# The expert stage in two halves, woven between two attention layers, and the first layer begun with half of the tokens

### What does this kernel compute?

```
x = x + tanh(g_xattn[0]) * L0_xattn(layernorm(x), ctx, Wq, Wk, Wv, Wo, q_norm, k_norm)
    # q = rms(x @ Wq); k = rms([ctx, x] @ Wk); v = [ctx, x] @ Wv; softmax(q k / sqrt(128)) v @ Wo
x = x + tanh(g_ffn[0]) * L0_ffn(layernorm(x))
    # s = softmax(x @ router + bias); w = top 8 of s, others 0; x * sum(w) + w @ expert_bias
x = x + tanh(g_xattn[1]) * L1_xattn(layernorm(x), ctx, mask, ...)
    # the same with keys and values of ctx only, plus a mask
x = x + tanh(g_ffn[1]) * L1_ffn(layernorm(x))
    # mxfp4(x) @ mxfp4(weight).T + bias, blocks of 32 with a power-of-two scale
```

### What was edited?

The expert stage is cut into two halves of four tiles. The first half's normalized rows, columns, logits and choice are done in the last slots of layer 0 (LAST, 6 to GROUPS, 1); the rest and the second half are put into the filling slots of layer 1 (group -1). The columns of layer 1's first half are made in its slot (-1, 4), those of the second half in (0, 0). The FFN weights are loaded, rounded and transposed one tile of 128 rows at a time in slots of layer 1's groups 0 and 7. Part of the expert stage's own addition (tiles 2 to 7) is scaled on ScalarE and added on GpSimd. The router bias is added by VectorE, and logits come by token at once. Layer 0 begins with the columns of four tiles and the context; the other four are made in its slots (-1, 3) to (-1, 5), their loads are issued behind the first weights, and two query sums go a slot later. The last output tile of layer 0 goes to s_bank0 instead of d_bank (`output_bank`). Several buffers are laid over xT and qT. The diff, cut; lines that begin with + or - are the change:

```diff
+        def values_last(g, s):
+            return at(g, s, 0, 2)
+        def sums_a_slot_late(g, s):
+            return at(g, s, -1, 5) or at(g, s, -1, 7)
...
-                if s == 1 or (s == 2 and filling(g)):
+                if s == 1:
                     for i in range(3):
                         piece(g + 1, i)
+                if s == 2 and filling(g):
+                    piece(g + 1, 0)
+                    context_load(sp)
+                    piece(g + 1, 1)
+                    token_loads(sp, 1)
+                    constant_loads(sp)
+                    piece(g + 1, 2)
                 if s == 2:
                     pieces_o(g)
...
+                if isinstance(g, int) and g * SLOTS + s >= UNITS - 3:
+                    i = g * SLOTS + s - (UNITS - 3)
+                    if i == 0:
+                        pool.wait_ge(L.kv_mm, KEY_TILES * GROUPS)
+                        pool.wait_ge(L.q_mm, UNITS)
+                    piece1(pool, layers[1], 0, i)
...
+                if at(g, s, -1, 2):
+                    pe.wait_ge(tr_lo, HT + NCT)
+                if at(g, s, -1, 4) or at(g, s, -1, 5):
+                    for i in range(2):
+                        pre_columns(pe, HT + 2 * (s - 4) + i)
+                if at(g, s, -1, 6):
+                    pe.wait_ge(tr_lo, TILES + NCT)
...
+                if at(g, s, GROUPS, 0):
+                    moe_router(pe, 0)
+                    moe_router(pe, 1)
...
+                if at(g, s, LAST, 7):
+                    for i in range(HT):
+                        moe_columns(pe, i)
+                if at(g, s, GROUPS, 0):
+                    moe_router(pe, 2)
+                    moe_router(pe, 3)
...
+                last = at(g, s, LAST, 7)
+                if last:
+                    inverse_sum(1)
+                    moe_normalize(dve, 0)
+                if at(g, s, GROUPS, 1):
+                    moe_largest(dve, 0)
...
+                if at(g, s, LAST, 6):
+                    stats(dve, 1, [0])
...
+                if at(g, s, -1, 3):
+                    moe_load(sp, 1)
+                for i in range(WT):
+                    if at(g, s, *W_LOAD[i]):
+                        wait(sp, w_quant, i)
+                        sp.dma_start(fwv[:, :], fw[i * P:(i + 1) * P, :]).then_inc(fw_in, 16)
...
+                if at(g, s, -1, 2):
+                    moe_own_add(pool, 0)
+                if at(g, s, -1, 4):
+                    norm_pool(pool, 2, [0])
+                if at(g, s, -1, 5):
+                    moe_own_add(pool, 1)
...
+                if at(g, s, -1, 2):
+                    moe_kept(pe, 0)
+                if at(g, s, -1, 4):
+                    for i in range(HT):
+                        moe_mix(pe, i)
+                    for i in range(HT, TILES):
+                        moe_columns(pe, i)
+                    for i in range(HT, TILES):
+                        moe_router(pe, i)
+                    for i in range(HT):
+                        pre1_columns(pe, i)
+                    pe.wait_ge(tr_lo, NCT + TILES + HT)
+                if at(g, s, -1, 5):
+                    moe_kept(pe, 1)
+                if at(g, s, -1, 6):
+                    for i in range(HT, TILES):
+                        moe_mix(pe, i)
...
+                if at(g, s, 0, 0):
+                    for i in range(HT, TILES):
+                        pre1_columns(pe, i)
+                    pe.wait_ge(tr_lo, NCT + 2 * TILES)
+                for i in range(WT):
+                    if at(g, s, *W_COLUMNS[i]):
+                        weight_columns(pe, i)
...
+                if at(g, s, -1, 2):
+                    moe_own_scaled(act, 0)
+                    moe_kept_copy(act, 0)
+                if at(g, s, -1, 4):
+                    for i in range(HT, TILES):
+                        moe_column_copy(act, i)
+                    moe_exp(act, 1)
+                    for i in range(HT):
+                        pre1_high(act, i)
+                if at(g, s, -1, 5):
+                    moe_kept_copy(act, 1)
+                    moe_own_scaled(act, 1)
+                if at(g, s, 0, 0):
...
+                if at(g, s, -1, 2):
+                    stats(dve, 1, [1])
+                    moe_own(dve, 0)
+                    moe_normalize(dve, 1)
+                if at(g, s, -1, 4):
+                    moe_mixed(dve, 0)
+                    stats(dve, 2, [0])
+                    moe_largest(dve, 1)
+                    pre1_columns_dve(dve, 0)
+                    moe_chosen(dve, 1)
+                if at(g, s, -1, 6):
+                    moe_mixed(dve, 1)
+                if at(g, s, -1, 7):
+                    stats(dve, 2, [1])
+                if at(g, s, 0, 0):
+                    pre1_columns_dve(dve, 1)
...
+        def pre_pe(pe):
+            pe.wait_ge(const_set, N_CONST)
+            for t in range(HT):
+                pre_columns(pe, t)
+            pe.wait_ge(c_in, 16 * NCT)
+            for t in range(NCT):
+                tr_pe(pe, HT + t, context_rows(t))
+        def pre_act(act):
+            for t in range(HT):
+                pre_high(act, t)
+            for t in range(NCT):
+                tr_act(act, HT + t, cols(cT, t)[0])
+        def pre_dve(dve):
+            stats(dve, 0, [0])
+            for t in range(HT + 2):
+                if t < HT:
+                    normalize(dve, 0, t, token_rows(t)).then_inc(xn_ready, 1)
                 if t >= 2:
-                    tr_dve(dve, NCT + l * TILES + t - 2, *cols(xT, t - 2))
+                    pre_low(dve, t - 2)
+            for t in range(NCT):
+                tr_dve(dve, HT + t, *cols(cT, t))
+            stats(dve, 0, [1])
...
+        def pre1_columns_dve(dve, h):
+            for i in range(HT + 2):
+                if i < HT:
+                    t = h * HT + i
+                    if t >= HT:
+                        dve.wait_ge(tr_mm, NCT + TILES + t - HT + 1)
+                    normalize(dve, 2, t, pre1_rows(t)).then_inc(xn_ready, 1)
+                if i >= 2:
+                    t = h * HT + i - 2
+                    hi, lo = cols(xT, t)
+                    dve.wait_ge(tr_hi, NCT + TILES + t + 1)
+                    dve.tensor_tensor(lo, pre1_bank[t][:, :].rearrange("p (c n) -> p c n", c=NC), hi.bitcast(F32),
+                                      ALU.subtract).then_inc(tr_lo, 1)
...
+        W_LOAD = [(-1, 6), (0, 3), (0, 7), (7, 2)]
+        W_ROUND = [((0, 1), (0, 2)), ((0, 4), (0, 5)), ((7, 0), (7, 1)), ((7, 3), (7, 4))]
+        W_COLUMNS = [(0, 4), (0, 7), (7, 3), (7, 6)]
+        w_bank = o_bank[1][:, 256:512].bitcast(BF16)
...
+        def weight_rounding(dve, i, part):
+            if part == 0:
+                largest, twice, inverse = [fwm[:, j, :] for j in range(3)]
+                dve.wait_ge(fw_in, (i + 1) * 16)
+                link(dve, dve.tensor_reduce(largest, row_blocks(fwv[:, :]), AX.X, ALU.max, apply_absolute_value=True))
+                link(dve, dve.tensor_scalar(largest, largest, LEAST, None, ALU.max))
+                dve.tensor_scalar(inverse.bitcast(U32), largest.bitcast(U32), EXP_MASK, EXP_MASK, ALU.bitwise_and,
+                                  ALU.bitwise_xor)
+                link(dve, dve.tensor_scalar(twice.bitcast(U32), largest.bitcast(U32), EXP_MASK, None,
+                                            ALU.bitwise_and))
+                dve.tensor_scalar(twice, twice, 0.5, None, ALU.mult).then_inc(w_unit, 1)
+            else:
+                dve.wait_ge(w_scaled, i + 1)
+                link(dve, dve.tensor_scalar(fwv[:, :], fwv[:, :], 3.0, -3.0, ALU.min, ALU.max))
+                link(dve, dve.tensor_scalar(fwa[:, :].bitcast(U32), fwv[:, :].bitcast(U32), EXP_MASK, None,
+                                            ALU.bitwise_and))
+                link(dve, dve.tensor_scalar(fwa[:, :], fwa[:, :], 0.5, ROUND, ALU.max, ALU.mult))
+                dve.tensor_tensor(fwv[:, :], fwv[:, :], fwa[:, :], ALU.add).then_inc(w_rounded, 1)
+        def weight_scaling(pool, i, part):
+            if part == 0:
+                pool.wait_ge(w_unit, i + 1)
+                pool.tensor_tensor(row_blocks(fwv[:, :]), row_blocks(fwv[:, :]), row_wide(2), ALU.mult)\
+                    .then_inc(w_scaled, 1)
+            else:
+                pool.wait_ge(w_rounded, i + 1)
+                pool.tensor_tensor(fwv[:, :], fwv[:, :], fwa[:, :], ALU.subtract).then_inc(w_step, 1)
+                pool.wait_ge(w_step, i + 1)
+                wait(pool, w_mm, i)
+                pool.tensor_tensor(row_blocks(fwb[:, :]), row_blocks(fwv[:, :]), row_wide(1), ALU.mult)\
+                    .then_inc(w_quant, 1)
+        def weight_columns(pe, i):
+            pe.wait_ge(w_quant, i + 1)
+            wait(pe, w_copied, i)
+            for c in range(NC):
+                mm = pe.transpose(w_bank[:, c * P:(c + 1) * P], fwb[:, c * P:(c + 1) * P], identb[:, :])
+            mm.then_inc(w_mm, 1)
+        def weight_copy(act, i):
```

(129 more changed lines are left out.)

381 lines of the change are left out of this document (165 added, 216 removed).

### What did one profiled run look like?

The page is one execution under the profiler, slowest core; times in us unless marked ns, Lnnn a source line. Parts: engine busy times, 40 slices in busy tenths (PEclk is TensorE's granted clock), DMA queues, the critical chain, the costliest instruction groups (busy, mean ns, idle before and its releaser), DMA issues.

```text
span 1486.7 us, 25975 instructions
## 1 busy us (share of the span) xinstructions
PE 1362.8 (92%) x7558; PEld 1147.8 (77%) x7560; DVE 981.8 (66%) x2389; ACT 851.0 (57%) x2233; POOL 864.2 (58%) x1042
## 2 busy tenths in 40 slices
PE   5789999999999999999999975689999999999836
PEld 4678888888888888888888752478888888888712
DVE  5256556566565665665665659757777777877886
ACT  3356565665565665665655532267767767767600
POOL 5476475475575674764854526256766766766333
PEclk9899999999999999999999996799999999999965
DMA  3011010010010110100100002011111111111001
GB/s 115 15 36 36 1 51 22 0 56 14 21 36 13 35 28 7 49 21 0 61 24 1 1 4 80 9 50 51 51 42 49 49 43 49 49 43 35 1 1 56
DMA packets 27381, 48.68 MB, mean 33 GB/s; under 512 B 3841, under 2 KB 3969, under 8 KB 27330
## 3 DMA queue, kind: packets, MB, share of 16 engines
q1 hardware_dynamic: 27330, 48.06, 10.3%
HBM read 45.95 MB, written 2.10 MB: 32 GB/s over the span
## 4 chain that ended last, share of the span: by engine, by line
PE 78%; DVE 10%; ACT 3%; issue 3%; POOL 1%; DMA 1%; DVEq 0%; SPq 0%; ACTq 0%; POOLq 0%
PE q_bank L277 9%; PE q_bank L279 9%; PE q_bank L278 9%; PE d_bank L277 6%; PE d_bank L279 6%; PE d_bank L278 6%; PE o_bank L277 4%; PE o_bank L279 4%; PE o_bank L278 4%; PE s_bank L895 3%; PE t_bank L484 3%; PE s_bank L277 2%; PE s_bank L279 2%; PE s_bank L278 2%; PE t_bank L318 2%
## 5 line engine op out<-in xcount | busy, mean ns | idle before, releaser
L427 POOL TENSOR_TENSOR probs<-probs,rs 128x512 f32<-128x512 f32 x128 | 133.2, 1041 | 212.3 <-DVE rs L716 212.3
L616 ACT ACTIVATE probs<-s_bank,nb,rq 128x320 f32<-128x320 f32 x256 | 156.5, 619 | 157.0 <-DVE nb L707 157.0
L277 PE MATMUL q_bank<-xT_lo,wq_hi 128*128 128x512 f32 x480 | 196.0, 408 | 4.7 <-DVE vc_lo L787 4.3
L279 PE MATMUL q_bank<-xT_hi,wq_hi 128*128 128x512 f32 x480 | 190.6, 397 | 0.0
L278 PE MATMUL q_bank<-xT_hi,wq_lo 128*128 128x512 f32 x480 | 190.5, 397 | 0.0
L293 POOL TENSOR_TENSOR rq<-rq_var,mhalf 128x8 f32<-128x8 f32 x64 | 105.6, 1651 | 96.4 <-DVE rq_var L326 96.3
L301 POOL TENSOR_TENSOR sq<-sq 128x512 f32<-128x512 f32 x64 | 82.6, 1291 | 126.7 <-ACT sq L309 126.6
L741 DVE TENSOR_TENSOR qT_lo<-q_bank,qT_hi 128x512 fp32r<-128x512 f32 x60 | 41.5, 691 | 166.4 <-ACT sq L309 166.4
L309 ACT ACTIVATE sq<-q_bank 64x512 f32<-64x512 f32 x240 | 142.2, 592 | 8.8 <-PE t_bank L318 6.0
L703 DVE TENSOR_REDUCE nmx<-s_bank 128x1 f32<-128x320 f32 x256 | 112.8, 482 | 2.0
L277 PEld LDWEIGHTS q_bank<-xT_lo,wq_hi 128*128 128x128 f32 x480 | 90.7, 189 | 28.1 <-DVE vc_lo L787 6.1
(11 more groups left out here) (284 smaller groups left out, 4267.8 us busy)
## 6 DMA issues: line engine op xcount, KB each, us to landing
raw_a<-in_wq SPq DMA_DIRECT2D x64, 256.0 KB, 2.7
raw_a<-in_wkv SPq DMA_DIRECT2D x32, 256.0 KB, 2.8
raw_o<-in_wo SPq DMA_DIRECT2D x32, 256.0 KB, 2.8
raw_o<-in_wo SPq DMA_DIRECT2D x8, 512.0 KB, 3.5
raw_a<-in_wo SPq DMA_DIRECT2D x8, 512.0 KB, 3.6
xs<-in_x SPq DMA_DIRECT2D x8, 256.0 KB, 5.0
out<-xs SPq DMA_DIRECT2D x8, 256.0 KB, 2.0
rows_in<-in_fw SPq DMA_DIRECT2D x1, 1024.0 KB, 5.7
```

The source lines that it names most:

```text
L277: pe.matmul(dst, lhs[0], rhs[1], start=start, stop=False)
L279: return pe.matmul(dst, lhs[0], rhs[0], start=False, stop=stop)
L427: pool.tensor_tensor(p2[:, :, 0:256], p2[:, :, 0:256], r2.to_broadcast([P, 2, 256]), ALU.mult)\
L616: act.activation(probs[:, par, j, 0:320], s_bank[j % 2][:, 0:320], ACT.Exp, bias=nb[:, par, j:j + 1], scale=rq[:, head, tile:tile + 1], ac ...
```

### How fast was the old version?

| | |
|---|---|
| time, median of 3 | 1490.43 us |
| the profiled execution's own time | 1488.44 us |
| its span | 1486.7 us |
| PE busy | 1362.8 us (92%) |
| DVE busy | 981.8 us (66%) |
| POOL busy | 864.2 us (58%) |
| ACT busy | 851.0 us (57%) |
| share of the chain that ended last | PE 78%, DVE 10%, ACT 3%, issue 3% |

### What was predicted before the run?

TensorE was taken to bound both attention layers, and a chain through VectorE the stretch between them. From 1490.4 us, minus 47 between layers, plus 13 coming back, minus 5 at the start gave 1451; predicted 1453, range 1436 to 1471.

### What happened to the run time?

New time over old: 0.9739, so faster.

The kernel after took 1449.3 us, the median of 4 runs (1447.5 to 1453.91), against 1488.93 us for the kernel before (4 runs, 1485.66 to 1491.4): ratio 0.9739, 95% interval 0.9713 to 0.9766, 39.6 us less. The profiled execution is the slowest of the four (1453.91 us, span 1452.1), so the two traces differ by 34.6 us only; runs of one kernel scatter by some microseconds with the granted clock, and what follows separates what a trace shows from what medians show.

A forecast was written before the change was run, and what follows sets the result against it.

The forecast's parts named there:

- new chain: Between the attention layers, after layer 0's last addition: altogether 20, say 22 us with hand-overs, against 68.7 before; saves 47.
- Two own-additions and the second half's logits: Between the layers, on the forecast chain: own-additions 3 us, logits 1.3 us.
- Four normalizations: Between the layers, on the forecast chain after layer 0's last addition: 2.2 us.
- Loading and rounding the FFN weights: Between the layers, on the old chain: 7.3 us until the weights have landed, 16.3 us of rounding them.
- What comes back: Losses in layer 1's first slot, layer 1's VectorE work and layer 0's last slots: together 13 us.
- the second half's columns: Inside the first slot of layer 1: they stop TensorE, about 5 us.
- the rounding: In layer 1, where VectorE is 79% busy: 16.3 us of weight rounding moves in, about 5 us visible.
- the end of layer 0: Layer 0's last slots take on the first half's columns and logits, about 3 us.
- The start: Kernel start: with half the tokens first, most of TensorE's 7.7 us wait for normalized rows goes; 5 us net gain.
- the late sums: Filling slots at the start: late query sums, with late columns, delay them a little, counted within the 5 us net.
- The way to the other side: Layer 0's tail, layer 1's first slot and weight steps: hand-overs stop TensorE, 3 us each, time 1496; chance slower 0.03.
- the sixteen steps on the weights: Woven rounding and scaling steps: less than one us each expected; 3 us each in the slower case.

### Why was the prediction right?

The prediction was 1453 us, range 1436 to 1471, and the time was 1449.3. The forecast direction and size hold, but the sum came out through terms that were off in both directions, and that it came so near is in part luck. The terms add up to 1451 us; the 2 us from there to 1453 have none.

**The main cause.** The change is faster because TensorE stands still much less between the two attention layers. From the last output tile of layer 0 to the start of layer 1's projections the kernel before took 68.8 us, the kernel after 20.1; the prediction counted 22 from the durations of the new chain. The largest part of this shown by a run is the overlap: with the first half's rows, columns, logits and choice moved behind layer 0 again, and nothing else changed, the stretch took 38.4 us and the kernel 1462.6 us instead of 1449.3. Its four runs stood in two pairs, 8.8 and 18.0 us above the kernel after. The second cause is a small item at the start, below, about as large: 12 to 14 us by itself.

The chain of 20 us has other parts than the prediction gave it. Two own-additions and the second half's logits, forecast at 4.3 us, run while VectorE waits for GpSimd's powers, and add nothing. Four normalizations, forecast at 2.2 us, took 3.7: the first two 1.19 and 1.26 us while GpSimd did its own-additions (883.4 to 886.0 us), the last two 0.99 us together. From the end of the second power to the projections, where the columns are made, 5.6 us passed instead of 4.2.

**Loading and rounding the FFN weights.** The prediction took them as 7.3 and 16.3 us, standing alone on the old chain. They did stand on it, but they hid another branch: with the whole weight preparation left out, the kernel before took 1477.9 us, only 9.6 less, since VectorE then waited 8.7 us for the router's logits. In the trace the stretch between the layers became 13.0 us shorter: the choice began 7.6 us earlier, and VectorE's eight own-additions took 5.5 us instead of 11.6, with GpSimd's work beside them over. With the preparation left out of the kernel after it took 1440.4 us, 8.9 less. What moving the weights into layer 1 takes from the gap it gives back there; about 1 us remains, less than the runs scatter.

**What comes back.** Forecast: 13 us, of them 5 for the second half's columns, 5 for the rounding and 3 for the end of layer 0. This term was mis-sized. The end of layer 0 took 3.7 us more for its last four tiles. In layer 1, 24 us were given back in the traces. From the start of the projections to the first scores it is 2.6. From the first scores to the first output tile it is 8.0 (37.3 us against 29.3), still 7.2 with the weights left out, so that is the second half's columns. The woven weights follow, 6.4 us in the first group and 6.9 behind it in the traces, though 8.9 us in all by the medians, for 5 in the forecast. Some 3 of the 6.9 are a lower clock among layer 1's last tiles, which the kernel before without any weight preparation shows too. In the first slot GpSimd had the power for the new rows behind a fold and a split; GpSimd's order of instructions in the kernel after, start and busy us:

```profile
922.14 1.27 POOL L318 TENSOR_TENSOR sq<-sq 128x512 f32<-128x512 f32 x1 [0.58 <-ACT sq L326]
923.37 1.29 POOL L968 TENSOR_TENSOR wo_lo<-raw_o,wo_hi 128x512 fp32r<-128x512 f32 x1
924.64 0.23 POOL L1326 TENSOR_SCALAR mv<-mv 128x4 f32<-128x4 f32 x1
924.95 1.04 POOL L1328 TENSOR_TENSOR rstd<-mv,mhalf 128x4 f32<-128x4 f32 x1
```

and TensorE's in the same stretch:

```profile
926.70 1.11 PE L1418 MATMUL d_bank<-ident,xn 128*128 128x128 f32 x4 [1.92 <-DVE xn L1332]
...
932.18 0.79 PE L294 MATMUL q_bank<-xT_lo,wq_hi 128*128 128x512 f32 x1 [1.40 <-DVE xT_lo L1436]
```

From 924.8 to 932.2 TensorE does nothing but transpose four tiles, and the granted clock of 920 to 940 is 0.73 to 0.76.

**The start.** Forecast: 5 us, from a shorter wait for normalized rows because only half of the tokens come first. The mechanism was wrong and the size too small. With the old start put back the kernel took 1464.9 us, 15.6 more. With only the two query sums put back into their own slots, and the half of the tokens kept, it took 1463.2, 13.9 more. The sums alone, moved a slot later in the kernel before, brought 12.4 us (1477.2 against 1489.6). TensorE had stood 3.2 us twice for GpSimd's addition of squares, and had run at a lowered clock after each. TensorE's wait for normalized rows did not shrink either, 12.3 us where it had been 7.7. Beginning with half of the tokens is worth about 2 us: 1.8 by the medians of the two kernels without late sums, inside the scatter of the runs, and 2.0 at the first scores of the two with them. The prediction had named the late sums as a small cost; they are the gain.

**Why the sum held.** By the traces: 13.4 won at the start and up to the last four tiles of layer 0, 3.7 lost there, 48.7 won between the layers, 24 given back in layer 1, together 34.4, against the 34.6 between the spans. Forecast were 5, 3, 47 and 10. The start and the stretch brought 10 us more than forecast, and the give-backs took 15 more: the errors nearly took each other out, by luck. The medians are 39.6 us apart, since the profiled run of the kernel after is its slowest.

**The way to the other side** was that each hand-over of the woven steps would stop TensorE in full slots, 3 us a time. Of the losses it named, the sixteen steps on the weights cost about 9 us by the medians, half a microsecond each, the stretch with the second half's columns 8 and the end of layer 0 3.7; not enough to eat the saving.

**What stays open.** Overlap (13.3), start (15.6) and weights (0.7) make 29.6 of the 39.6 us. As the overlap alone is uncertain by some 5 us, the rest is 5 to 15 us, and it is a difference, not a measurement. In the stretch between the layers itself, 30.4 of the 48.7 us stand already with the first half behind layer 0 again (68.8 to 38.4), and 13.0 went with the weights alone in the kernel before. If these add up, the other 17 lie in how the stretch is now built: the second half done in filling slots, own-additions on ScalarE and GpSimd, logits by token at once. No run separates these. What lowers the clock at the end of layer 1 in some of the traces stays open too.

### What carries over to other kernels?

A long item on the chain is worth only the distance to the next branch: before moving it, read when the operand that comes after it would have been ready (here the logits, 7.6 us earlier than the rounding's end). Splitting a serial stage so that its first half runs under the stage before it pays, and the places where the second half is woven in must be priced from the slots that take it. Short waits in a filling stage deserve a look of their own: two waits of 3.2 us cost over 12, with the slow clock behind them, and were mended by doing a product one slot later.

### What did the runs show of the hardware?

Two waits of TensorE, of 3.2 us each, were followed by stretches at a granted clock of 0.66 and 0.50, 1.2 GHz being the lower level; three matmuls of 256 columns took 0.64 us in the second of them, and 0.35 us at full clock when the waits were gone. By the Trainium skill, TensorE: Matmul & The Clock Gate, section What's actually happening, "the default state is throttled, and activity releases the throttle"; the trace agrees: after the first wait the clock stood at 1.00 again from 50 to 55 us, behind a stretch in which TensorE was busy throughout.

VectorE's scaled addition of two operands in SBUF, 128x512, took 1.51 us on average while GpSimd split weights in SBUF beside it and 0.75 us when GpSimd's work had ended earlier. The Trainium skill, SBUF — State Buffer, section Who interferes with whom, says that a VectorE instruction with two SBUF inputs contends with a GpSimd instruction that reads SBUF; the trace agrees with that too.

One kernel's four runs fell at 1458.1 and 1467.3 us in pairs, with mean granted clocks of 0.966 to 0.967 and 0.954 to 0.955: time and clock moved together, by as much as some of the effects measured here. What set the clock in either pair is not shown.
